# Second expert layer: results gathered per token by one-hot products in PSUM instead of indirect adds to DRAM

## What was changed

- The results of a step are no longer multiplied by gb and added to DRAM. They are multiplied by the gates (yg), split in a high and a low fp32r part (ygh on ScalarE, ygl on VectorE), and multiplied on TensorE by one-hot matrices (hot, 128 x 512: row r has a 1 in the column of the token that it belongs to). VectorE builds hot from an iota and the token numbers.
- The products add up in four PSUM banks (ACC, one per sequence) over the 8 experts; the steps therefore take the 8 experts of 4 sequences one after the other. UP has 2 banks instead of 4, and Y 1 instead of 2.
- The 129th tokens (yxh, yxl) come in with the last expert through a one-hot of their own (hotX). Their block computes the W2 product transposed, with the bias as a product of its own.
- After 8 experts ScalarE takes a bank out with gb as a scale (evict), TensorE transposes it back (back), VectorE adds it to X (add), and each sequence is stored once by a plain DMA.
- The gathers read their row numbers from token without a copy (idx).
- X isn't stored ahead of the steps, and the modulation of layer 2 no longer spreads gb over the partitions (gbB).

```diff
--- before.py
+++ after.py
...
-        modulation("m1", I["c1"], I["wmod1"], False, [(GA, gaB), (GB, gbB)], gbN)
+        modulation("m1", I["c1"], I["wmod1"], False, [(GA, gaB)], gbN)
...
-                        for b in range(B):
-                            sp.dma_start(out[b].rearrange("(i p) d -> p i d", p=P), X[:, b * NT:(b + 1) * NT, :]).then_inc(s_out, 16)
...
                         nc.vector.tensor_copy(tokenL[:, :], topf[:, P:P + 1])
-                        for k, src in enumerate((topf, topv)):
-                            last = nc.vector.tensor_scalar(over[:, k, :], iotaE[:, :], rowf[:, 1:2], src[:, P:P + 1],
-                                                           ALU.is_equal, ALU.mult)
-                        last.then_inc(s_val, 1)
+                        nc.vector.tensor_copy(lastF[:, :], topf[:, P:P + 1])
+                        nc.vector.tensor_copy(lastG[:, :], topv[:, P:P + 1]).then_inc(s_val, 1)
                         dve.wait_ge(s_back, 1)
                         nc.vector.tensor_copy(token[:, :, :].rearrange("p b e -> p (b e)"), bank[0][:, 0:P])
-                        nc.vector.tensor_copy(gates[:, :, :].rearrange("p b e -> p (b e)"), bank[1][:, 0:P])
-                        nc.vector.tensor_copy(tokenX[:, :], bank[2][0:B, 0:E])
-                        nc.vector.tensor_copy(gatesX[:, :], bank[2][0:B, E:2 * E]).then_inc(s_x, 1)
+                        nc.vector.tensor_copy(tokenF[:, :, :].rearrange("p b e -> p (b e)"), bank[0][:, 0:P])
+                        nc.vector.tensor_copy(gates[:, :, :].rearrange("p b e -> p (b e)"), bank[1][:, 0:P]).then_inc(s_x, 1)
...
+                        nc.tensor.transpose(GBT[:, 0:B], gbN[:, :], ident[0:B, 0:B]).then_inc(s_gb, 1)
...
                             pe.wait_ge(s_ge, e + 1)
+                            cols = slice(e * B, (e + 1) * B)
+                            nc.tensor.matmul(YT[:, cols], b2[0:1, e, :], one[0:1, 0:1].broadcast_to([1, B]), start=True, stop=False)
                             for c in range(FC1):
-                                last = nc.tensor.matmul(bank[3 + e // 4][0:B, (e % 4) * D:(e % 4 + 1) * D], ax[:, e, c, :], W2[:, e, c, :],
-                                                        start=(c == 0), stop=(c == FC1 - 1))
+                                last = nc.tensor.matmul(YT[:, cols], W2[:, e, c, :], ax[:, e, c, :], start=False, stop=(c == FC1 - 1))
                         last.then_inc(s_dn, 1)
+                        pe.wait_ge(s_yT, 1)
+                        nc.tensor.transpose(YN[:, 0:D], yxT[:, :, :].rearrange("d b e -> d (b e)"), ident[:, :]).then_inc(s_y, 1)
...
+                        act.wait_ge(s_y, 1)
+                        act.activation(yxh[:, :], YN[:, 0:D], ACT.Copy, scale=lastG[:, 0:1]).then_inc(s_yh, 1)
...
+                        dve.wait_ge(s_gb, 1)
+                        nc.vector.tensor_copy(gbT[:, :], GBT[:, 0:B])
                         dve.wait_ge(s_dn, 1)
-                        for k in range(2):
-                            es = slice(4 * k, 4 * k + 4)
-                            last = nc.vector.tensor_tensor(yx[:, es, :], bank[3 + k][0:B, :].rearrange("b (e d) -> b e d", e=4),
-                                                           b2[0:B, es, :], ALU.add)
-                        ch(last)
-                        ch(nc.vector.tensor_tensor(yx[:, :, :], yx[:, :, :], gbN[:, :].unsqueeze(1).broadcast_to([B, E, D]), ALU.mult))
-                        ch.end()
-                        nc.vector.tensor_tensor(yx[:, :, :], yx[:, :, :], gatesX[:, :].unsqueeze(2).broadcast_to([B, E, D]), ALU.mult)
-
+                        nc.vector.tensor_copy(yxT[:, :, :].rearrange("d b e -> d e b"),
+                                              YT[:, 0:P].rearrange("d (e b) -> d e b", e=E)).then_inc(s_yT, 1)
+                        dve.wait_ge(s_yh, 1)
+                        nc.vector.scalar_tensor_tensor(out=yxl[:, :], in0=YN[:, 0:D], scalar=lastG[:, 0:1],
+                                                       in1=yxh[:, :].bitcast(F32), op0=ALU.mult, op1=ALU.subtract)
...
-                GT, UP, Y = bank[0], bank[1:5], bank[5:7]
+                GT, UP, Y, ACC = bank[0], bank[1:3], bank[3], bank[4:8]
+                EVICT, BACK = 2, 3
 
                 def at(n):
 
-                    half, r = divmod(n, 2 * E)
-                    return slice((2 * half + r % 2) * G, (2 * half + r % 2 + 1) * G), r // 2
-
-                def added(eng, n):
-
-                    eng.wait_ge(s_add[n % 2], 16 * G * (n // 2 + 1))
+                    return divmod(n, E)
+
+                def ended(n):
+
+                    return n >= E and n % E == EVICT, n // E - 1
+
+                def returned(n):
+
+                    q, k = divmod(n, E)
+                    return (q - 1) * G + k - BACK if q and BACK <= k < BACK + G else None
 
                 with nc.Block() as block:
+                    @block.sync
+                    def _(sp):
+                        for b in range(B):
+                            sp.wait_ge(s_xa, b + 1)
+                            sp.dma_start(out[b].rearrange("(i p) d -> p i d", p=P), X[:, b * NT:(b + 1) * NT, :]).then_inc(s_fin, 16)
+                        sp.wait_ge(s_fin, 16 * B)
+
                     @block.gpsimd
                     def _(pool):
-                        def gather(n):
-                            pool.wait_ge(s_idx, n + 1)
+                        pool.iota(iota[:, :], pattern=[[1, S]], base=0, channel_multiplier=0, allow_small_or_imprecise_dtypes=True)\
+                            .then_inc(s_io, 1)
+                        for n in range(STEPS):
+                            q, e = at(n)
                             if n >= HRING:
                                 pool.wait_ge(s_tr, n - HRING + 1)
                             for m in range(G):
+                                b = q * G + m
                                 pool.indirect_dma_start(hg[:, n % HRING, m, :], None, rows1,
-                                                        bass.IndirectOffsetOnAxis(ap=idx[:, n % IRING, m:m + 1], axis=0))\
+                                                        bass.IndirectOffsetOnAxis(ap=token[:, b, e:e + 1], axis=0))\
                                     .then_inc(s_g[n % HRING], 16)
-
-                        def add(n):
-                            pool.wait_ge(s_yo, n + 1)
-                            if n >= 2:
-                                added(pool, n - 2)
-                            if n == STEPS // 2:
-                                added(pool, n - 1)
-                            for m in range(G):
-                                pool.indirect_dma_start(out_rows, bass.IndirectOffsetOnAxis(ap=idx[:, n % IRING, m:m + 1], axis=0),
-                                                        yo[:, n % YRING, m, :], None, compute_op=ALU.add).then_inc(s_add[n % 2], 16)
-
-                        for n in range(AHEAD - 1):
-                            gather(n)
-                        for n in range(STEPS):
-                            if n + AHEAD - 1 < STEPS:
-                                gather(n + AHEAD - 1)
-                            if n:
-                                add(n - 1)
-                        add(STEPS - 1)
-
-                        added(pool, STEPS - 2)
-                        added(pool, STEPS - 1)
-                        for e in range(E):
-                            if e:
-                                pool.wait_ge(s_left, 16 * e)
-                            pool.indirect_dma_start(out_rows, bass.IndirectOffsetOnAxis(ap=tokenX[:, e:e + 1], axis=0),
-                                                    yx[:, e, :], None, compute_op=ALU.add).then_inc(s_left, 16)
-                        pool.wait_ge(s_left, 16 * E)
 
                     @block.tensor
                     def _(pe):
@@ -1981,6 +1957,9 @@
                             pe.wait_ge(s_g[n % HRING], 16 * G * (n // HRING + 1))
                             if n:
                                 pe.wait_ge(s_lo, n)
+                            done = sum(returned(k) is not None for k in range(n - 1))
+                            if done:
+                                pe.wait_ge(s_xa, done)
                             for m in range(G):
                                 last = nc.tensor.transpose(GT[:, m * P:(m + 1) * P], hg[:, n % HRING, m, :], ident[:, :])
                             last.then_inc(s_tr, 1)
@@ -1989,33 +1968,66 @@
                             _, e = at(n)
                             pe.wait_ge(s_lo, n + 1)
                             for c in range(FC1):
-                                if n:
-                                    pe.wait_ge(s_ge, (n - 1) * FC1 + c + 1)
+                                if n * FC1 + c >= 2:
+                                    pe.wait_ge(s_ge, n * FC1 + c - 1)
                                 cols = slice(c * P, (c + 1) * P)
```

(221 more changed lines are left out.)

## The program it belongs to

```python
def _L1_ffn_ref(x, router_w, w1, b1, w2, b2):
    capacity = max(1, int(Sz * CAP_FACTOR / E) + 1)          # 129
    scores = jax.nn.softmax(jnp.einsum('bsd,ed->bse', x, router_w), axis=-1)
    gate_vals, sel_idx = jax.lax.top_k(jnp.swapaxes(scores, 1, 2), capacity)
    tokens = x[b_idx, sel_idx]                               # b, e, 129, d
    h = jnp.einsum('becd,edh->bech', tokens, w1) + b1[None, :, None, :]
    h = jax.nn.gelu(h, approximate=False)
    y = jnp.einsum('bech,ehd->becd', h, w2) + b2[None, :, None, :]
    gated = y * gate_vals[..., None]
    return jnp.zeros_like(x).at[b_idx, sel_idx].add(gated)
...
h = _layernorm(x, axis=-1) * (1 + cb) + sb
x = x + gb * _L1_ffn_ref(h, ...)
return x
```

## The kernel as it stood

| | us |
|---|---|
| time before, median of 3 | 3963.31 (3960.41 to 3963.72) |
| span of the profiled execution | 3957.5 |

### Profiler output for the unedited kernel

One profiled execution on the slowest core, in us unless ns is written; L12 is line 12 of the kernel. 1 busy time (PEld: TensorE's weight loads), 2 busy tenths in 40 slices (PEclk: granted clock), 3 DMA queues, 4 the chain that ended last, 5 costly groups with the idle time before them and its releaser, 6 DMA issues. The chain is left out here.

```text
span 3957.5 us, 77979 instructions
## 1 busy us (share of the span) xinstructions
PE 3192.0 (81%) x24014; PEld 2463.0 (62%) x24016; DVE 2712.1 (69%) x6557; ACT 2106.7 (53%) x5144; POOL 1734.3 (44%) x1915
## 2 busy tenths in 40 slices
PE   6999999999999996499991688888888886566763
PEld 3666666666666655389990476777676775566663
DVE  5999999998999984943335487877777786522121
ACT  3666666666666762045550466666676664222221
POOL 1121211111211111167770466666676675138886
PEclk9999999999999995799995799999899998568886
DMA  2000000000000001111113000000000000403332
GB/s 79 1 0 0 0 0 0 0 0 0 0 0 0 0 1 46 53 38 47 47 47 92 7 2 2 2 2 2 2 2 2 2 2 1 133 20 42 42 42 28
DMA packets 93953, 77.84 MB, mean 20 GB/s; under 512 B 19856, under 2 KB 85648, under 8 KB 93088
## 3 DMA queue, kind: packets, MB, share of 16 engines
q0 software_dynamic: 31520, 34.77, 4.6%
q1 hardware_dynamic: 53744, 35.79, 3.1%
q10 hardware_dynamic: 8448, 4.20, 0.4%
HBM read 44.76 MB, written 29.95 MB: 19 GB/s over the span
## 5 line engine op out<-in xcount | busy, mean ns | idle before, releaser
L483 POOL TENSOR_TENSOR PN<-PN,rec 128x512 f32<-128x512 f32 x256 | 266.3, 1040 | 1131.8 <-DVE rec L425 1131.8
L1500 DVE TENSOR_SCALAR PT<-duo 128x384 int32<-128x384 int32 (+1 forms) x768 | 413.9, 594 | 222.7 <-PE duo L1689 215.9
L510 ACT ACTIVATE PN<-duo,nmax 128x512 f32<-128x512 f32 (+3 forms) x1024 | 526.3, 533 | 16.5 <-DVE nmax L418 14.0
L418 DVE TENSOR_REDUCE nmax<-duo 128x1 f32<-128x512 f32 (+3 forms) x1024 | 430.4, 480 | 86.5 <-PE duo L573 85.4
L429 DVE TENSOR_SCALAR PN<-PN,rec 128x128 f32<-128x128 f32 (+2 forms) x768 | 450.0, 638 | 9.0
L1577 ACT ACTIVATE PT<-PT 128x384 f32<-128x384 f32 (+1 forms) x768 | 374.2, 558 | 143.7 <-DVE PT L1500 143.7
L587 PE MATMUL duo<-ident,PN 128*128 128x128 f32 x2560 | 354.5, 277 | 96.7 <-DVE PT L435 61.6
L571 PE MATMUL duo<-KH,QS 128*128 128x256 f32 (+2 forms) x1024 | 413.5, 405 | 4.1 <-DVE QS L408 4.0
L518 ACT ACTIVATE PT<-duo 128x512 f32<-128x512 f32 x384 | 234.5, 611 | 324.2 <-PE duo L587 324.2
L587 PEld LDWEIGHTS duo<-ident,PN 128*128 128x128 f32 x2560 | 273.1, 141 | 142.1 <-ACT PT L518 55.6
L1398 POOL TENSOR_TENSOR PT<-PT,Dg 128x256 f32<-128x256 f32 x256 | 196.2, 767 | 325.4 <-ACT PT L1577 324.8
(11 more groups left out here) (357 smaller groups left out, 8077.8 us busy)
## 6 DMA issues: line engine op xcount, KB each, us to landing
rows<-hn_h SPq DMA_DIRECT2D x32, 256.0 KB, 2.3
W<-in_w SPq DMA_DIRECT2D x3, 1792.0 KB, 12.6
hg<-rows,idx POOLq DMA_INDIRECT x264, 2.5
X<-in_x SPq DMA_DIRECT2D x16, 256.0 KB, 5.3
yg<-ffn SPq DMA_DIRECT2D x16, 256.0 KB, 3.5
yg<-ffn ACTq DMA_DIRECT2D x16, 256.0 KB, 3.8
Y<-in_w SPq DMA_DIRECT2D x2, 2048.0 KB, 10.0
out<-X SPq DMA_DIRECT2D x16, 256.0 KB, 4.2
```

Source lines behind the costliest of these rows:

```text
L418: ins = nc.vector.reduce_max(nmax[:, h % 2, i:i + 1], bank[(3 * h + k) % SRING][:, c:c + (i + 1) * P], AX, negate=True)
L483: pool.tensor_tensor(pn, pn, rec[:, h % 4, 3:4].broadcast_to([P, S]), ALU.mult).then_inc(s_pp, 1)
L510: ins = act.activation(PN[:, h % 4, pc:pc + (i + 1) * P], bank[(3 * h + k) % SRING][:, c:c + (i + 1) * P], ACT.Exp, bias=nmax[:, h % 2, i: ...
L1500: nc.vector.tensor_scalar(PT[:, h % PRING, c:c + w].bitcast(I32), bank[(3 * h + k) % SRING][:, m:m + w].bitcast(I32), 0x7FFFFFFF, None, AL ...
```

## On the chip

Faster: a run takes 2.3% less time than it did.

The changed kernel takes 3871.12 us (3869.37 to 3873.78) against 3961.86 us for the kernel before in the same comparison: a ratio of 0.9773, 95% interval 0.9761 to 0.9786, or 91 us less.

The account below looks back on a forecast made before the run. TensorE was to replace GpSimd as the bound of the steps. From 3537 us, 288 for steps, 18 for returns, 6 for 129th tokens and 24 for the end gave a 3873 us span; predicted time 3882 us, 8 in 10 between 3855 and 3935.

Parts of the forecast that it names:

- TensorE becomes the bound, at 9.3 us a step: In the 32 steps: TensorE bounds instead of GpSimd, with 8.8 us of products plus 0.5 us, 9.3 us a step.
- the wait for Gelu through two UP banks: In each step: two UP banks make TensorE follow Gelu, which adds 0.5 us to 8.8 us.
- The clock rises to 1.00: In the steps: TensorE's clock goes from 0.82 to 1.00, as in the earlier expert stage where TensorE was busy without a break.
- VectorE and ScalarE stay hidden: In the steps: VectorE's one-hots and splits, 5.5 us a step, and ScalarE's 4.2 us stay hidden.
- The returns add 18 us, the 129th tokens 6: In the steps: twelve returns with a wait for the one GT bank add 18 us, the 129th tokens 6.
- The end takes 24 us: Behind the steps: last product, eviction, four transposes back, adds and store take about 24 us in place of 46.
- The stages ahead of the steps stay as long as they were: Before the steps: the 129th tokens' block some 7 us longer, the modulation about as much shorter; full-clock pace starts at 3537 us.
- the pace: Over the steps: 31 steps of 9.3 us are 288 us.
- the sum: Whole kernel: start at 3537 us, steps, returns, 129th tokens and end give a span of about 3873 us, against 3957.5.
- 6 us for the time above the span: Whole kernel: the measured time lies about 6 us above the span.

## Afterwards

### Why the prediction was right, and where its terms were off

The change was forecast to take the time from 3963 to 3882 us, and it was measured at 3871 us, 91 us less than before. The main cause of the gain: GpSimd issued four indirect adds of 1.58 us a step beside four gathers of 0.98 us, and this held the step at about 12.7 us. In 250 us it was busy with them for 203.6 us; of its gaps 47.0 us were its own issue and 1.5 us a wait for results. Without these adds, and with nothing put in their place, the kernel before took 3781 us and its step 6.81 us, all of it TensorE's. The stretch from the first to the last W2 matmul was 368.2 us with the indirect adds and 211.0 without them; the one-hot products and their waits make it 305.2, so the change keeps 63 of these 157 us. The second cause is the end, which fell from 49.2 to 17.5 us after the last W2 matmul. There stood eight more adds, each issued after the one before had landed: with them alone left out the kernel took 26 us less.

That adds pass through GpSimd at all is what the Trainium skill states ("DMA: Bandwidth & Descriptors", SWDGE vs HWDGE vs iDMA: an accumulating DMA is issued from GpSimd only; Rules for kernel authors: a later access of the same bytes waits for the earlier DMA's semaphore). No run here tries it otherwise. What the two cost is in the trace: 1.58 us of GpSimd for each add of 128 rows in the steps, and 2.6 to 2.8 us from the issue of a chained add to its landing.

Point by point:

- *TensorE becomes the bound, at 9.3 us a step.* Right: 9.01 us. Its own work was forecast at 8.8 and is 8.7 (0.44 + 2.8 + 3.57 + 1.86 us); what is left for the wait for Gelu through two UP banks, put at 0.5, is 0.3.
- *The clock rises to 1.00.* Right: 1.00 over the steps, after 0.82. Before, TensorE idled in nearly every step for gathers that stood behind GpSimd's adds, 70.7 us in the stretch of 250 us. With these adds left out the clock was 1.00 too.
- *VectorE and ScalarE stay hidden.* Right, but only just. With the four products of the low parts left out of the eight new ones the plain step fell to 8.46 us and no further, though TensorE's own work was then 7.7: a ring from the W2 product over yt, yg, ygh, the high parts and Gelu back to TensorE held it. VectorE's work per step is 4.7 us by its groups (four one-hots of 0.48, four operations of 0.69), below the 5.5 put down. The one-hots cost less than their size suggests: 0.48 us for 128 x 512, where an operation of the same shape with two tensors in SBUF takes 0.69. The Trainium skill states why ("VectorE: DVE Perf Modes", What auto-detection actually checks): one source and the destination in SBUF allow a faster mode that a two-tensor fp32 operation doesn't get. The two durations agree with it.
- *The returns add 18 us, the 129th tokens 6.* Near: 11 returns of 1.93 us are 21 (behind the twelfth no further step had to wait for GT), three intervals longer by 1.82 us are 5.5. Of each 1.93 us only 0.44 is TensorE's work. The rest is a wait for VectorE's add, which stood behind the step's results; with the transposes and the add put ahead of the W2 product the kernel took 3853 us, 18 us less.
- *The end takes 24 us.* Measured 20.8 from the start of the last W2 product. In the last window TensorE's clock is 0.82, and each of the four returns takes 1.5 to 2.0 us, one after the other through the one GT bank.
- *The stages ahead of the steps stay as long as they were.* This term missed: the first W2 matmul comes 6.1 us later. The block of the 129th tokens got 6.8 us longer, as forecast (7): with W2 as the stationary operand its 32 products (64 records) take TensorE 15.1 us instead of 9.9 and 4.8 us of bias products come on top, while what follows them in the block is some 2 us shorter. The modulation ended 7.5 us earlier, as forecast, but 0.6 of these were there before it began, and only 2.7 were left when the 129th tokens were gathered. Nearly all of the loss falls before the rows of the second expert layer are written, in stages that the change doesn't touch. In the mean over the changed kernel and two variants of it, against the kernel before and two of it, the lead shrinks from 5.6 to 1.9 us, so the loss is more than one execution's drift; its cause stays open. The last 2 us are the start of the steps, above all the rows of the second step, which land 3.8 us after the last gather began instead of 2.5 (3.5 and 3.7 us in the two variants of the changed kernel); no run gives the reason.

The misses are of both signs: +6 at the start, +3 in the returns, about -9 in the pace (31 times 0.3 us), -3 at the end. So the span came out at 3868.9 us where the sum had 3873, by luck as much as by care. The rest of the distance between 3882 and 3871 is what was put on top of the span. The sum with its 6 us for the time above the span gives 3879, and 3 of the 3882 stand in no term. The 6 us are what lies between the median time of the kernel before, 3963, and the span of one execution, 3957.5; where a time and the span of the same execution are both known, they differ by 1.7 to 3.5 us.

### What to carry to other kernels

A scatter-add by indirect DMA is priced by the engine that issues it and by its landing, if one add must follow another; compare that per step with the one-hot product on the engine that has room, and take the bound of the *next* engine as the floor (here 6.8 us by TensorE, which the new products and a wait raised to 9.0). When such work moves into a pipeline, look at what each in-order engine has ahead of it: the same transposes and the same add cost 1.9 us or 0.4 us in a return step by their place in the order alone. Work taken out of TensorE pays only until the next ring (here 8.46 us), and may lengthen a wait behind which the clock falls, as it did in 5 of 11 return steps.

### What the runs showed that was not expected

- Less work for TensorE made some steps longer. With the four products of the low parts left out of each step, its wait in the 11 return steps grew from 1.3 to 2.2 us. Behind five of these waits the clock fell: over the next 3 us the granted clock was 0.54 to 0.73, a mix of the levels 1.2 and 2.4 GHz, and the step rose from 10.94 to between 12.1 and 12.3 us. Behind the other six, as long, it stayed at 1.00, as it did behind all eleven waits of 1.3 us. The Trainium skill describes the pattern ("TensorE: Matmul & The Clock Gate", HAM oscillation — how this bites in real kernels): a wait between groups of matmuls lets the next group start at the lower clock. Five of the eleven waits here agree with it, and six don't.
- Taking the 128 indirect adds out of the kernel before let TensorE run without a single gap (202.00 of 202 us busy), although each step still gathered 512 rows from DRAM.
